# Audio tower kernel: the set-up of the phase retrieval is moved into the stage that computes its inputs

### What is the reference?

```python
ao = (gelu(off_in @ hop_w1 + hop_b1) @ hop_w2 + hop_b2).reshape(B, L, H, P + 1)
center = jnp.tanh(ao[..., :P]) * PI
width = jax.nn.sigmoid(ao[..., -1:]) * 2 + 0.1
weights = jnp.exp(-0.5 * deltas ** 2 / (width ** 2 + 1e-06))
off_ph = center[:, :, :, None, :] + deltas[..., None] * 0.1
oc, os_ = (jnp.cos(off_ph), jnp.sin(off_ph))
qc = (pce * oc - pse * os_).reshape(B, L, H * Wn, P)
qs = (pse * oc + pce * os_).reshape(B, L, H * Wn, P)
...
ws = (retrieved * weights[..., None]).sum(axis=3)
head_out = ws / (weights.sum(axis=3, keepdims=True) + 1e-06)
...
gate_cum = jnp.clip(jnp.cumsum(gate, axis=1), 1.0, None)
kv_ret = (kv_cos * key_cos[..., None] + kv_sin * key_sin[..., None]).sum(axis=2)
kv_ret = kv_ret / (jnp.sqrt(gate_cum) * sqrtP)
```

### What does the change do?

The window weights are split four quads and four (six and two before). The first four are finished within the inputs, and their turning into `mT` stands at the end of that block; the second four get their widths, exponentials and totals at the end of the inputs, their weighted sums and division on VectorE after `turn11` of quad 0 and `turn01` of quad 1 of the retrieval, and their turning into `mT` on TensorE (`mt`) and ScalarE (`mc`) between the retrieval's steps. The positions of quads 0 to 3 are added within the inputs on VectorE, and the two foldings and the sines of quad 0 are taken there on ScalarE. The root of all gate sums (ScalarE's square root and VectorE's reciprocal) is replaced by a power on GpSimd, quad by quad (`pw`). `heads` is set up in the inputs.

```diff
-IN_QUADS = NQ - 2
+IN_QUADS = NQ - 4
...
-IN_WEIGHTS = (("widths", "scalar", ("tg", 5)),
-              ("reciprocals", "vector", ("cv0", 6)),
-              ("weights", "scalar", ("cen1", 6)),
-              ("totals", "gpsimd", ("gv", 6)),
-              ("sums", "vector", ("wid", 6)),
-              ("normalise", "vector", ("wid", 7)))
-def attention_inputs(nc, sb, bank, sem, w, s, table, split, hid, cen, key, sto, both, wid, gat):
+IN_AHEAD = (
+    ("zero 0", "gpsimd", ("gv", 1)),
+    ("heads 0", "vector", ("scale", 7)),
+    ("add 0", "vector", ("scale", 3)),
+    ("add 1", "vector", ("scale", 4)),
+    ("add 2", "vector", ("scale", 5)),
+    ("add 3", "vector", ("scale", 6)),
+    ("fold 0", "scalar", ("gelu1", 3)),
+    ("fold 1", "scalar", ("gelu1", 4)),
+    ("fold 2", "scalar", ("gelu1", 5)),
+    ("fold 3", "scalar", ("gelu1", 6)),
+    ("widths 0", "scalar", ("tg", 3)),
+    ("reciprocals 0", "vector", ("cv0", 4)),
+    ("weights 0", "scalar", ("cen1", 4)),
+    ("totals 0", "gpsimd", ("hx", 6)),
+    ("sums 0", "vector", ("scale", 7)),
+    ("normalise 0", "vector", ("wid", 6)),
+    ("widths 1", "scalar", ("tg", 7)),
+    ("reciprocals 1", "vector", ("wid", 7)),
+    ("weights 1", "scalar", ("sto", 7)),
+    ("sines 0", "scalar", ("sto", 7)),
+    ("totals 1", "gpsimd", ("gv", 7)),
+)
...
+        def extra(eng, piece):
+            kind, n = piece.split()
+            n = int(n)
+            if kind == "add":
+                eng.wait_ge(emptied["cen0"], n + 1)
+                eng.wait_ge(emptied["cen1"], n + 1)
+                ahead.add(v, n)
+            elif kind == "fold":
+                ahead.fold(eng, n)
+            elif kind == "zero":
+                ahead.zero(eng)
+            elif kind == "heads":
+                ahead.spread_heads(eng)
+            elif kind == "sines":
+                ahead.first_sines(eng)
+            else:
+                if kind == "widths":
+                    eng.wait_ge(wid_ready, (IN_QUADS, NQ)[n])
+                (first, ahead.second)[n][kind](eng)
...
+                for j in range(IN_QUADS // 2):
+                    job, u = at[j]
+                    pe.wait_ge(emptied[job], u + 1)
+                    pe.wait_ge(first["split_ready"], 2)
+                    ahead.turn_weights(features(ring[j][:, 0:QF], LP), j)
...
+                    dve.wait_ge(ahead.mt_psum, j + 1)
+                    v.tensor_copy(ahead.rows(j), ring[j][0:64, 0:QF]).then_inc(ahead.mt_done, 1)
...
+AHEAD = 4
+class Ahead:
+    def __init__(self, nc, sb, sem, w, s, cen, wid, split, st):
+        self.nc, self.w, self.s, self.cen, self.split = nc, w, s, cen, split
+        self.heads, self.mT = sb("heads", [128, 8, 128], st), sb("mT", [128, NQ * LP], st)
+        self.cs = sb("cs0", [128, 4, 2, LP], st)
+        self.second = window_weights(nc, sem, w, s, "wb", (IN_QUADS, NQ), wid, split, self.angles(0),
+                                     sb("wb_room", [HP, (NQ - IN_QUADS) * QT * H * 2], st))
+        (self.added, self.trig_step, self.cs_ready, self.heads_ready, self.zeros_ready, self.mt_psum,
+         self.mt_done) = (sem("at_" + n) for n in ("added", "trig_step", "cs_ready", "heads_ready", "zeros_ready",
+                                                   "mt_psum", "mt_done"))
+    def angles(self, u):
+        return self.cen[:, u * 2 * QF:(u + 1) * 2 * QF]
+    def add(self, eng, u):
+        c = features(self.angles(u), LP)
+        eng.tensor_tensor(c, c, row_of(self.s["pos"][:, :], 4), ALU.add).then_inc(self.added, 1)
+    def zero(self, pool):
+        self.nc.gpsimd.memset(self.heads[:, :, :], 0.0).then_inc(self.zeros_ready, 1)
+        self.nc.gpsimd.memset(self.mT[:, :], 0.0).then_inc(self.zeros_ready, 1)
+    def spread_heads(self, dve):
+        dve.wait_ge(self.zeros_ready, 2)
+        one = self.w("ident", 64, 0, 64)
+        x, y = (one[:, c:c + 32].rearrange("p (a o) -> p a o", o=1).broadcast_to([64, 32, P]) for c in (0, 32))
+        self.nc.vector.tensor_tensor(self.heads[0:64, :, :].rearrange("p j (h f) -> p (j h) f", f=P).bitcast(F32R), x, y,
+                                     ALU.add).then_inc(self.heads_ready, 1)
+    def fold(self, act, n):
+        t, x = features(self.angles(0), LP), self.cs[:, :, n % 2, :]
+        f = self.nc.scalar.activation
+        if n == 0:
+            act.wait_ge(self.added, 1)
+            f(x, t, ACT.Abs).then_inc(self.trig_step, 1)
+        elif n == 1:
+            f(x, t, ACT.Abs, bias=self.w("minus_half", 128, 0, 1)).then_inc(self.trig_step, 1)
+        else:
+            act.wait_ge(self.trig_step, n - 1)
+            f(x, x, ACT.Abs, bias=self.w("minus_one")).then_inc(self.trig_step, 1)
+    def first_sines(self, act):
+        for n in range(2):
+            act.wait_ge(self.trig_step, n + 3)
+            x = self.cs[:, :, n, :]
+            self.nc.scalar.activation(x, x, ACT.Sin, bias=self.w("half_pi"), scale=-PI_BELOW).then_inc(self.cs_ready, 1)
+    def turn_weights(self, out, j):
+        for t in range(4):
+            c, h = (4 * j + t) * 64, t % 2 * HP
+            x = self.nc.tensor.transpose(out[0:64, t // 2, h:h + HP], self.split[:, c:c + 64], self.w("ident", HP, 0, HP))
+        x.then_inc(self.mt_psum, 1)
+    def rows(self, j):
+        return self.mT[0:64, j * QF:(j + 1) * QF].bitcast(F32R)
...
-    ("mask10", 0), ("tw01", 1), ("qd1", 1),
+    ("mask10", 0), ("tw01", 1), ("pw", 2), ("qd1", 1),
 ]
+WEIGHTS_AFTER = ("turn11", 0), ("turn01", 1)
+TURNS_AFTER = {("mt", 2): ("qry0", 2), ("mt", 3): ("mt", 2), ("mc", 2): ("qd1", 1), ("mc", 3): ("mc", 2)}
...
+        for j in range(IN_QUADS // 2, NQ // 2):
+            for name in ("mt", "mc"):
+                order.insert(order.index(TURNS_AFTER[name, j]) + 1, (name, j))
...
+            elif name == "pw":
+                pool.wait_ge(cum_ready, 1)
+                g(root[:, u * QT:u * QT + QT], cum[:, u * QT:u * QT + QT], w("minus_half", HP), ALU.pow).then_inc(root_ready, 1)
...
+            if name[0:4] == "trig" and u == 0:
+                return
...
+            elif name == "mc":
+                act.wait_ge(ahead.mt_psum, u + 1)
+                f(features(ahead.rows(u), LP), features(psF[0:64, :], 512)[:, :, LP:2 * LP], ACT.Copy).then_inc(mt_done, 1)
...
-                pe.wait_ge(root_ready, 1)
+                pe.wait_ge(root_ready, u + 1)
...
+            elif name == "mt":
+                pe.wait_ge(ahead.second["split_ready"], 2)
+                pe.wait_ge(mt_done, u)
+                ahead.turn_weights(features(psF, 512)[:, :, LP:2 * LP], u)
...
-                c = features(cen_of(u), LP)
-                v.tensor_tensor(c, c, row_of(s["pos"][:, :], 4), ALU.add).then_inc(added, 1)
+            if name == "add" and u >= AHEAD:
+                ahead.add(v, u)
...
+                if name == "vector" and (entry, u) == WEIGHTS_AFTER[0]:
+                    ahead.second["sums"](eng)
+                if name == "vector" and (entry, u) == WEIGHTS_AFTER[1]:
+                    ahead.second["normalise"](eng)
...
-                nc.gpsimd.memset(heads[64:128, :, :], 0.0).then_inc(zeros_ready, 1)
-                nc.gpsimd.memset(mT[64:128, :], 0.0).then_inc(zeros_ready, 1)
-                pool.wait_ge(zeros_ready, 2)
-                ww["totals"](pool)
...
-                def turn_weights(j):
-                    act.wait_ge(mt_psum, j + 1)
-                    f(mT[0:64, j * QF:(j + 1) * QF].bitcast(F32R), turned_in[j][0:64, 0:QF], ACT.Copy)\
-                        .then_inc(mt_done, 1)
-                ww["widths"](act)
-                ww["weights"](act)
-                act.wait_ge(cum_ready, 1)
-                f(cum[:, :], cum[:, :], ACT.Sqrt, scale=float(P)).then_inc(cum_root, 1)
-                f(spare[:, :], w("half_pi", 1), ACT.Sin)
-                for j in range(3):
-                    turn_weights(j)
-                turn_weights(3)
...
-                for j in range(3):
-                    turn_weights(j)
-                turn_weights(3)
                 steps(act, "scalar")
 
             @block.tensor
             def _(pe):
-                def turn_weights(j):
-                    for t in range(4):
-                        c = (4 * j + t) * 64
-                        x = nc.tensor.transpose(turned_in[j][0:64, t * HP:t * HP + HP], split[:, c:c + 64],
-                                                w("ident", HP, 0, HP))
-                    x.then_inc(mt_psum, 1)
                 m, ps = w("mask", HP), psO
                 g = gat[:, :].rearrange("p (q h b) -> p q h b", h=2, b=4)
                 mm(ps[0:HP, 0:32], m[:, 0:HP], g[:, :, 0, :], start=True, stop=True)
                 mm(ps[0:HP, 32:64], m[:, HP:2 * HP], g[:, :, 0, :], start=True, stop=False)
                 mm(ps[0:HP, 32:64], m[:, 0:HP], g[:, :, 1, :], start=False, stop=True).then_inc(cum_psum, 1)
-                for j in range(3):
-                    turn_weights(j)
-                pe.wait_ge(ww["split_ready"], 2)
-                turn_weights(3)
```

(88 more changed lines are left out.)

### Where does the old version spend its time?

One profiled execution on the slowest core, in us unless ns is written; L12 is line 12 of the kernel. 1 busy time (PEld: TensorE's weight loads), 2 busy tenths in 40 slices (PEclk: granted clock), 3 DMA queues, 4 the chain that ended last, 5 costly groups with the idle time before them and its releaser, 6 DMA issues. The chain is left out here.

```text
span 424.3 us, 6726 instructions
## 1 busy us (share of the span) xinstructions
PE 356.1 (84%) x2292; PEld 215.4 (51%) x2292; DVE 286.8 (68%) x599; ACT 266.7 (63%) x441; POOL 150.9 (36%) x153
## 2 busy tenths in 40 slices
PE   8993019999999426999999986599999999999992
PEld 6672005655556314877777766344444444434431
DVE  1268979666767677999999942466656676767631
ACT  3369935655669398898888530376666656666560
POOL 0000058766755514666666633221303111110100
PEclk9999558988999555899999995589999999999997
DMA  8100000000000000000000000000101010010011
GB/s 251 55 2 2 0 0 2 0 2 0 2 2 2 0 0 0 2 2 2 2 2 2 3 2 0 0 2 0 24 3 24 2 23 20 7 26 15 9 26 25
DMA packets 8569, 5.72 MB, mean 13 GB/s; under 512 B 8124, under 2 KB 8252, under 8 KB 8408
## 3 DMA queue, kind: packets, MB, share of 16 engines
q1 hardware_dynamic: 8536, 5.29, 4.6%
HBM read 3.25 MB, written 2.04 MB: 12 GB/s over the span
## 5 line engine op out<-in xcount | busy, mean ns | idle before, releaser
L1310 POOL TENSOR_TENSOR cen<-cen,main 125x8 f32<-125x8 f32 x16 | 26.9, 1681 | 57.3 <-DVE cen L1562 30.2
L919 POOL TENSOR_TENSOR turned<-ua,vb 128x250 f32<-128x250 f32 x32 | 26.1, 817 | 39.0 <-DVE vb L1057 39.0
L1341 ACT ACTIVATE h<-A,main 128x500 f32<-128x500 f32 x56 | 35.3, 672 | 3.2 <-PE A L1381 3.2
L1590 DVE TENSOR_TENSOR zg<-sto,G 128x500 f32<-128x500 f32 x32 | 21.6, 674 | 22.5 <-PE G L1429 14.4
L920 POOL TENSOR_TENSOR turned<-ua,vb 128x250 f32<-128x250 f32 x32 | 30.9, 966 | 0.0
L1389 PE MATMUL A<-h,main 128*64 128x500 f32 x128 | 30.4, 595 | 0.0
L567 PE MATMUL in<-main,xn 125*128 125x125 f32 x32 | 6.1, 326 | 27.1 <-DVE xn L653 27.1
L1355 POOL TENSOR_TENSOR key<-gw,key 125x64 f32<-125x64 f32 x8 | 2.6, 322 | 70.1 <-DVE key L1557 70.1
L1485 ACT ACTIVATE sto<-A,main 128x500 f32<-128x500 f32 x32 | 21.5, 674 | 8.4 <-PE A L1389 8.4
L1056 DVE TENSOR_TENSOR ua<-cs,at_ab 128x500 f32<-128x500 f32 x32 | 21.2, 663 | 3.9 <-ACT cs L941 3.9
L1027 PE MATMUL at_p<-sm,cont_val 125*64 125x250 f32 (+1 forms) x256 | 23.3, 325 | 0.0
(11 more groups left out here) (269 smaller groups left out, 993.1 us busy)
## 6 DMA issues: line engine op xcount, KB each, us to landing
main<-main_pack SPq DMA_DIRECT2D x1, 2436.5 KB, 10.5
tower_out<-y SPq DMA_DIRECT2D x8, 125.0 KB
tower_out<-y SPq DMA_DIRECT2D x8, 124.0 KB
win<-windows SPq DMA_DIRECT2D x4, 152.3 KB
tok<-tok_pack SPq DMA_DIRECT2D x1, 128.5 KB, 2.1
```

Of the source, the lines that this page charges most:

```text
L919: g(x[:, 0, :], y[:, 0, :], z[:, 0, :], ALU.subtract)
L1310: nc.gpsimd.tensor_tensor(N.rstd[u % 2][:, :], N.var[u % 2][:, :], w("minus_half", HP), ALU.pow)\
L1341: x = nc.scalar.activation(dst[:, :], src, ACT.Relu, bias=bias)
L1590: v.tensor_tensor(zg[n][:, :], zr[n % 2][:, :], G[:, 0:QF], ALU.mult).then_inc(zg_done, 1)
```

### How long did it take before?

| what | before |
|---|---|
| time, median of 3 runs (lowest to highest) | 423.09 us (422.15 to 424.43) |
| profiled execution: its own time, its span | 426.12 us, 424.3 us |
| busy over the span: TensorE, VectorE, ScalarE, GpSimd | 84%, 68%, 63%, 36% |
| 140 to 150 us: busy TensorE, VectorE, ScalarE, GpSimd; granted clock | 3.94, 8.11, 3.64, 5.71 us; 0.50 |
| 150 to 160 us | 2.23, 6.98, 9.05, 0.89 us; 0.50 |
| 160 to 170 us | 7.02, 7.77, 8.40, 5.00 us; 0.50 |
| 170 to 180 us | 10.00, 9.35, 8.19, 5.78 us; 0.82 |
| 190 to 210 us (20 us) | 18.55, 20.00, 17.64, 14.78 us; 1.00 |
| DMA | mean 13 GB/s over the span |

### What happened to the run time?

The edit cost 2.4% of the run time.

The changed kernel takes 433.15 us (median of 4 runs, 430.87 to 433.80); the kernel before took 422.62 us (4 runs) beside it. The ratio is 1.0237, with a 95% interval from 1.0182 to 1.0293. Times in this document are medians over all runs of a kernel, while ratios leave out runs more than 1.5% above its fastest, which tells most for the kernel with both edits of experiment 4 (421.65 us over ten runs, 419.26 us over the five that stay). The profiled execution took 433.80 us, its span is 432.0 us.

The account below looks back on a forecast made before the run. At the retrieval's start no engine is full: a chain sets the time. 423.1 - 11.4 + 3.4 + 1.1 + 6.6 = 422.8 us, lowered to 422.3 us as the ScalarE wait may be partly hidden; range 417 to 427 us.

Parts of the forecast that it names:

- The gain of the set-up: Start of the retrieval to its first turn: 16.8 us falls to 3.4 us, so 13.4 us go.
- The end of the inputs: Tail of the inputs: the sines, 2.14 us, end that block about 2 us later, leaving some 11.4 us gained.
- The position additions: VectorE in the retrieval: one addition leaves the division's place, lowering that cost to 1.1 us; no cost charged in the inputs.
- Sums in quad 0: VectorE, ahead of quad 1's keys: the second weights' sums, estimated at 3.5 us, delay quad 1's turn by 3.4 us.
- Division in quad 1: VectorE in the retrieval: four quads' division estimated at 2.4 us, less an addition of positions, costs 1.1 us.
- The wait of ScalarE: Retrieval: `mc` waits for TensorE's turns behind `qry0` of quad 2; next copy and sines come about 6.6 us late.
- The strongest way to the other side: TensorE at half its clock in ScalarE's wait, and inputs lengthened by 2 us by added pieces: about 427 us.

Follow-up runs that it names:

- experiment 4: Changed kernel with sums, division and `heads` moved behind the last hop additions, and the second weights' turning behind the second foldings: 421.65 us, ratio to the kernel before 0.9927.

### Why the prediction failed

**Main cause of the outcome.** The change does take 13.8 us out of the retrieval's start, and loses 22.5 us elsewhere. The largest single pieces are two positions in an engine's order. First, on VectorE in the inputs, the set-up of `heads` and the sums of the first weights stand ahead of the hop additions of quad 6: ScalarE idles 8.06 us. With these two and the division alone moved behind the last hop additions the kernel took 427.42 us instead of 433.15 us. Second, on ScalarE in the retrieval, two copies of turned weights stand where their turns are not there yet: 5.28 us of waiting. With these alone moved it took 426.71 us. With both moved it took 421.65 us, level with the 422.02 us of the kernel before in the same runs (ratio 0.993). What is left of the gain goes to two places. VectorE's second sums and division take 4.4 us in the traces (from the first turn of quad 0 to the first query copy of quad 1, 22.74 us with them and 18.34 us without; without them the kernel took 417.01 us). And the inputs stay longer than the 82.4 us of the kernel before even in the mended order: 86.7 us in two traces, 91.3 us in a third.

**The gain of the set-up: right.** The time from the start of the retrieval to its first turn was to fall by 13.4 us, from 16.8 us to 3.4 us; the traces show 13.8 us, from 16.7 to 2.9 us.

**The end of the inputs: the step that failed.** Of all that moved into the inputs the prediction charged the sines alone, which would "end that block about 2 us later". The tail did grow by 2.5 us, from 5.4 us (last storage tanh to first gate matmul) to 7.9 us. But the quads themselves grew by 7.5 us, from 76.9 us (62.19 to 139.12 us) to 84.5 us (62.46 to 146.92 us). All other pieces moved into the inputs were given no price in the sum. With `heads`, the sums and the division moved behind the last hop additions the quads took 78.8 us in two traces and 82.8 us in a third, so most of the 7.5 us was the place of these pieces; the rest has no shown cause. By the busy share they look free (before the change VectorE was busy 5.6 to 7.1 of 10 us in the stretches from 80 to 130 us), but an engine with idle time still does its list in order, and a block of 8.7 us (121.41 to 130.1 us) ahead of a step that ScalarE and TensorE need next is a wait of that size, whatever the average. In the kernel before, the same sums stood behind the last hop additions, and the division behind the last quad's widths, where the quads' additions and widths were already done. The order in the change's own list showed this ahead of any run.

**The position additions: rightly left out.** They too went onto VectorE in the inputs, 2.16 us each, but one at a time: with three of them put back into the retrieval the inputs were 0.5 us shorter and the time was 432.93 us, the same.

**Sums in quad 0: right.** The second weights' sums were to delay the turn of quad 1 by 3.4 us; measured are 3.5 us between the first turns of quads 0 and 1 (12.87 us against 9.42 us).

**Division in quad 1: right by itself, with a loss beside it that was not counted.** The division was put at 1.1 us net. From the first turn of quad 1 to its query copy the changed kernel lost 2.8 us (11.49 us against 8.71 us). With both positions mended the same stretch is 9.87 us, 1.2 us over the kernel before, and without second sums and division it is 8.97 us. The other 1.6 us lie where TensorE's clock fell: in the changed kernel TensorE waited 2.40 us for VectorE there, the granted clock was 0.50 from 178 to 181 us, and the 16 weighting matmuls took 2.77 us against 1.50 us in the kernel before.

**The wait of ScalarE: right.** ScalarE's copies of the turned weights, waiting for TensorE, were to delay the next query copy by 6.6 us; measured are 6.3 us between the query copies of quads 1 and 2 (16.58 us against 10.31 us), and 6.4 us in the time when it was mended. The forecast of 422.3 us lies 0.5 us under the sum of the terms in the hope that part of this wait might be hidden; next to none was.

**The strongest way to the other side** was put at 427 us: TensorE at half its clock in ScalarE's wait, and the pieces lengthening the inputs by 2 us. The direction was right and these 2 us a quarter of what the inputs' quads lost.

### What carries over to other kernels?

When work is moved into an engine's idle time, ask what the next step in that engine's order is and who waits for it; a long run of small operations is put behind the last step that feeds another engine, or perhaps cut into single operations, as the additions here were (for the sums this was not tried). A copy that waits for another engine is placed in the order where its source is already done, not where its own engine seems free. And a gain at a stage's start is worth only what the stages around it don't charge for the moved work, so these are summed one by one, from their own timelines.

### What did the runs show of the hardware?

Some operations of VectorE and GpSimd slow each other when they run at the same time. The addition of positions took 1.14 us with GpSimd idle (kernel before, at 153.82 us) and 2.16 us beside GpSimd's operations in the inputs; a sum of 128 columns took 0.34 us alone and 1.30 us beside them; GpSimd's scaling of values took 2.00 us beside an addition of positions and 1.04 us with VectorE idle. Not every pair does: the hop additions, which read one input from PSUM, took 0.67 us beside a GpSimd operation too. The Trainium skill says in "SBUF — State Buffer", section "SBUF: two separate sides", that for some of their operations the two engines share a pair of ports as "an exclusive lock, not a bandwidth split". The trace agrees as far as it goes: the sum's extra 0.96 us is of the order of the GpSimd operation beside it (1.26 us), not a small percentage.

The granted clock fell toward its lower level (0.50) inside the inputs, at different places in programs whose inputs are the same. The kernel with only the inputs' slots moved, and the one with both positions mended, are equal up to the retrieval. The view of busy time by stretch gives, for the first of them (after the times: busy time of TensorE, weight loads, VectorE, ScalarE and GpSimd, then the clock):

```profile
96.00:100.00 4.00, 4.00 (x12) 2.06 (x11) 3.71 (x6) 2.32 (x4) 3.92 (x4) 0.57 0.00 0
116.00:120.00 4.00, 3.66 (x14) 1.68 (x14) 2.49 (x6) 3.97 (x9) 3.92 (x4) 1.00 0.00 0
120.00:124.00 4.00, 3.62 (x24) 2.10 (x22) 2.85 (x5) 4.00 (x8) 2.03 (x3) 1.00 0.02 4
```

and for the second:

```profile
96.00:100.00 4.00, 4.00 (x37) 3.23 (x36) 3.10 (x3) 0.65 (x2) 4.00 (x4) 1.00 0.00 0
116.00:120.00 4.00, 3.62 (x14) 2.20 (x14) 3.09 (x5) 3.80 (x8) 2.38 (x2) 0.59 0.01 4
120.00:124.00 4.00, 4.00 (x25) 3.75 (x26) 0.49 (x2) 1.79 (x3) 3.63 (x6) 0.50 0.00 0
```

The first falls to 0.57 at 96 to 100 us, with TensorE recorded as busy in all of that stretch, and not at 116 to 124 us; the second keeps 1.00 at 96 to 100 us and falls to 0.50 at 120 to 124 us, after a wait of TensorE of 2.25 us at 114.9 us. In the kernel before two quads with such a fall took 10.5 us each (80.55 to 91.01 and on to 101.47 us, from one quad's first hop matmul to the next), the others 8.78 us. The two programs, equal in this stage, took 86.7 and 91.3 us for it, so some 4.6 us of a single trace's inputs are chance, and lengths of that stage are compared with that in mind; why the clock falls at one place and not at another was not tried. The times of the runs, which are over several executions, carry the verdicts here.
